# A four-layer transformer stack on one core: idle transposes and a new order of steps in the prologue

## What was changed

TensorE gets two new runs of transposes of the identity, 50 ahead of the turn of the first tokens and 26 between the query and key products and `restack`; their result, in a bank that `restack` overwrites, is read by nobody. The selectors are built in two halves: the first before the first norm, the second after the turn. The sine moves behind the splitting of the parts and its exponential behind the query copies. The first half of the value products moves behind the first key copy, the second half behind the scores of unit 1, and VectorE's copies of both behind the maxima of units 1 and 2. The key banks are renumbered to suit. The norm of the second sequence starts three ticks later, and its turn and products two ticks later.

```diff
-def plan_qkv(t, s, l, second=6, late=4):
+def plan_qkv(t, s, l, second=6, values=((2, 3), (4, 5))):
...
-    at(t + 2, "pe", "v", s, l, 0)
-    at(t + 3, "v", "v", s, l, 0)
-    at(t + late, "pe", "v", s, l, 1)
-    at(t + late + 1, "v", "v", s, l, 1)
+    for i, (product, copy) in enumerate(values):
+        at(t + product, "pe", "v", s, l, i)
+        at(t + copy, "v", "v", s, l, i)
...
-    [(-1, norm(0), 1), (6, qkv0, 1), (24, norm(0), 2)],
+    [(2, norm(0), 1), (8, qkv0, 1), (24, norm(0), 2)],
...
 plan_norm(-20, 0, 0)
 at(-14, "v", "setup_scale")
-qkv0(-14, 0, 13, 8)
-at(-12, "v", "selectors")
-at(-12, "a", "setup_sin")
+at(-21, "v", "selectors", 0)
+at(-15, "pe", "idle_turns", 50)
+qkv0(-14, 0, 13, ((6, 12), (12, 13)))
+at(-12, "v", "selectors", 1)
+at(-8, "pe", "idle_turns", 26)
+at(-7, "a", "setup_sin")
+at(-5, "a", "setup_exp")
 for _e in ("pe", "v", "a"):
     at(-6, _e, "restack")
...
-        early_k_bank = [ctx_bank, dense_bank[2], dense_bank[0], dense_bank[1]]
+        early_k_bank = [dense_bank[1], dense_bank[0], ctx_bank, dense_bank[2]]
...
             def v_rows(s, l, i):
                 if ATT[s, l] == 0:
                     pe.wait_ge(load_v, 16 * LOADS_V)
-                    if i:
-                        pe.wait_ge(early_k_done, 4)
+                    pe.wait_ge(early_k_done, i + 1)
...
             def restack():
 
                 pe.wait_ge(lo_done, 2)
-                pe.wait_ge(v_done, 2)
                 pe.wait_ge(select_done, 2 * len(PAIRS))
...
+            def idle_turns(n):
+
+                for _ in range(n):
+                    pe.transpose(early_q_bank[0][:, 0:P], ident[:], ident[:])
```

More of the change, by code:

```diff
@@ L153, in plan_out, with qkv0 @@
         at(t + i + 1, "v", "residual", s, l, i)
-def qkv0(t, s, second=6, late=4):
+def qkv0(t, s, *places):
     plan_turn(t, s, 0)
-    plan_qkv(t + 3, s, 0, second, late)
+    plan_qkv(t + 3, s, 0, *places)
 def block0(t, s):
@@ L926, in setup_sin, with setup_exp @@
                 act.activation(sin_t[:, 14:16, :], sin_t[:, 12:14, :], ACT.Sin).then_inc(setup_a, 1)
+            def setup_exp():
                 act.wait_ge(setup_a, 1)
@@ L931, in _ @@
             do = {"feature_half": feature_half, "stack": lambda s, l, c: stack(act, s, l, c), "hi": hi, "mid": mid, "gelu": gelu, "down": down, "expert": expert,
-                  "store": store, "restack": restack, "setup_sin": setup_sin}
+                  "store": store, "restack": restack, "setup_sin": setup_sin, "setup_exp": setup_exp}
             act.dma_start(xy[0][:, 2:4, :], T["x"][0].rearrange("(t p) d -> p t d", p=P)[:, 2:4, :]).then_inc(x_in[0], 16)
@@ L980, in setup_scale, with selectors @@
                 assert n_setup[0] == SETUP_SCALE
[L982 to L986, removed]
+            def selectors(side):
+                if side == 0:
+                    v.wait_ge(consts, CONST_IDENT)
+                    link(v.memset(select, 0.0))
+                    link(v.tensor_reduce(ident32, ident[:].rearrange("p (g c) -> p c g", c=32), AX_X, ALU.add))
                 for r, parts_of in enumerate(PAIRS):
-                    for side, x in enumerate(parts_of):
-                        v.tensor_copy(select[:, :, 3 * side + x, r * DH:(r + 1) * DH],
-                                      ident32.rearrange("p (e d) -> p e d", e=2)).then_inc(select_done, 1)
+                    v.tensor_copy(select[:, :, 3 * side + parts_of[side], r * DH:(r + 1) * DH],
+                                  ident32.rearrange("p (e d) -> p e d", e=2)).then_inc(select_done, 1)
             def restack():
@@ L1462, in _ @@
             do = {"turn_tokens": turn_tokens, "qk": qk, "v": v_rows, "project": project, "hidden": hidden,
-                  "ff_out": ff_out, "turn_expert": turn_expert, "down": down, "expert": expert, "up": up, "setup": setup, "restack": restack}
+                  "ff_out": ff_out, "turn_expert": turn_expert, "down": down, "expert": expert, "up": up, "setup": setup, "restack": restack, "idle_turns": idle_turns}
             pe.wait_ge(consts, 2)
```

## The program it belongs to

```python
# L0, for x of shape (4, 512, 256), 16 heads of 16
h = layernorm(x, gamma1, beta1)
Q, K, V = (split_heads(h @ W + b) for W, b in ((Wq, bq), (Wk, bk), (Wv, bv)))
attn = softmax(where(causal, Q @ K.T / sqrt(16), -inf))
x1 = x + merge_heads(attn @ V) @ Wo + bo
x2 = x1 + gelu(layernorm(x1, gamma2, beta2) @ W1 + b1) @ W2 + b2
x = x + gate_score * (x2 - x)
# L1: adapter with an expert chosen by itok_B_0_15, then layernorm
# L2: feed-forward with weights chosen by itok_B_0_7, then layernorm
# L3: scale and shift from silu(sin/cos(timestep)) @ W_ada; attention with
#     fside bias and mask; feed-forward
emb = silu(concat([sin(e), cos(e)])) @ W_ada + b_ada     # sin of setup_sin
```

## Where the time went without the edit

| | before |
|---|---|
| median of 3 runs | 1150.39 us (1149.09 to 1150.68) |
| profiled execution, its own time | 1148.26 us |
| profiled execution, span | 1146.2 us |
| TensorE busy (matmul) | 1001.6 us, 87% |
| VectorE busy | 703.7 us, 61% |
| ScalarE busy | 694.9 us, 61% |
| GpSimd busy | 235.7 us, 21% |
| chain that ended last | TensorE 54%, VectorE 19%, ScalarE 16%, issue 10%, DMA 0% |
| granted TensorE clock, mean | 0.979 |

### Its profile

One profiled execution on the slowest core, in us unless ns is written; L12 is line 12 of the kernel. 1 busy time (PEld: TensorE's weight loads), 2 busy tenths in 40 slices (PEclk: granted clock), 3 DMA queues, 4 the chain that ended last, 5 costly groups with the idle time before them and its releaser, 6 DMA issues.

```text
span 1146.2 us, 22123 instructions
## 1 busy us (share of the span) xinstructions
PE 1001.6 (87%) x7746; PEld 663.6 (58%) x7834; DVE 703.7 (61%) x1964; ACT 694.9 (61%) x1608; POOL 235.7 (21%) x362
## 2 busy tenths in 40 slices
PE   4878889798889898899789899899897999899868
PEld 3445556455546566466556476566574657657545
DVE  5668773745855747945772757746738764764750
ACT  3556665673765765675665757676656775675731
POOL 8300020000320240530040000630720170080000
PEclk9889999998999999999999999999999999999989
DMA  6878425115162454854735128667385487944500
GB/s 170 222 161 199 75 74 111 39 47 102 36 140 75 90 174 129 187 200 125 143 94 113 38 93 182 206 179 195 113 204 171 139 204 234 230 138 174 176 1 18
DMA packets 118351, 154.78 MB, mean 135 GB/s; under 512 B 12956, under 2 KB 80924, under 8 KB 118244
## 3 DMA queue, kind: packets, MB, share of 16 engines
q1 hardware_dynamic: 113636, 147.04, 48.3%
q0 software_dynamic: 1936, 3.97, 1.3%
q10 hardware_dynamic: 2672, 2.36, 0.6%
HBM read 134.47 MB, written 18.88 MB: 134 GB/s over the span
## 4 chain that ended last, share of the span: by engine, by line
PE 54%; DVE 19%; ACT 16%; issue 10%; DMA 0%; DVEq 0%; ACTq 0%
PE bank L1337 15%; PE bank L1326 9%; PE bank L1433 8%; PE bank L1288 5%; PE bank L1447 5%; PE bank L1412 3%; DVE mrow L1169 3%; DVE bias L1178 3%; ACT gT L901 3%; ACT bias L854 3%; PE bank L1302 2%; ACT prob L851 2%; PE bank L1312 2%; ACT L901 2%; ACT pT L862 2%
## 5 line engine op out<-in xcount | busy, mean ns | idle before, releaser
L854 ACT ACTIVATE bias<-bias,mrow 128x512 f32<-128x512 f32 x256 | 184.0, 719 | 191.6 <-DVE mrow L1178 189.5
L1178 DVE CUSTOM_DVE_ANT_0 bias<-bank,bias 128x512 f32<-128x512 f32 x256 | 175.5, 687 | 195.9 <-PE bank L1412 91.6
L851 ACT ACTIVATE prob<-bank,mrow 128x128 f32<-128x128 f32 (+3 forms) x256 | 134.9, 528 | 194.6 <-DVE mrow L1169 193.1
L1169 DVE TENSOR_REDUCE mrow<-bank 128x1 f32<-128x128 f32 (+3 forms) x256 | 124.1, 486 | 169.0 <-PE bank L1418 167.8
L1433 PE MATMUL bank<-ident,bias 128*128 128x128 f32 x1024 | 157.5, 277 | 37.4 <-ACT pT L862 29.5
L1433 PEld LDWEIGHTS bank<-ident,bias 128*128 128x128 f32 x1024 | 122.2, 142 | 111.3 <-ACT bias L854 56.8
L1326 PE MATMUL bank<-hT,w 128*128 128x512 f32 x384 | 181.7, 604 | 1.3 <-ACT hT L878 1.0
L1412 PE MATMUL bank<-ks,qs 128*128 128x512 bf16 (+3 forms) x425 | 143.5, 338 | 40.1 <-ACT prob L851 34.5
L1337 PE MATMUL bank<-w,gT 128*128 128x256 f32 x768 | 174.3, 381 | 0.0
L1337 PEld LDWEIGHTS bank<-w,gT 128*128 128x128 f32 x768 | 142.5, 190 | 20.2 <-issue 2.7
L821 POOL TENSOR_TENSOR bias<-bias,negmask 128x256 f32<-128x256 f32 x180 | 118.4, 690 | 127.0 <-DMA bias<-in_fside_Bx16xSxS 124.7
(11 more groups left out here) (157 smaller groups left out, 1136.5 us busy)
## 6 DMA issues: line engine op xcount, KB each, us to landing
bias<-in_fside_Bx16xSxS SPq DMA_DIRECT2D x128, 512.0 KB, 4.3
w<-in_L_cond_W SPq DMA_DIRECT2D x16, 1024.0 KB, 5.4
qs<-q_parts SPq DMA_DIRECT2D x30, 384.0 KB, 10.4
ks<-k_parts SPq DMA_DIRECT2D x30, 384.0 KB, 12.0
q_parts<-parts SPq DMA_DIRECT2D x80, 128.0 KB
k_parts<-parts SPq DMA_DIRECT2D x48, 128.0 KB
w<-in_L_cond_Wi SPq DMA_DIRECT2D x4, 1024.0 KB, 4.9
w<-in_L_cond_Wo SPq DMA_DIRECT2D x4, 1024.0 KB, 5.6
```

The lines of the kernel that those rows point to most:

```text
L851: act.activation(prob_of(U), score_bank[U % 2][:, 0:n], ACT.Exp, bias=mrow[:, U % ROW_RING:U % ROW_RING + 1], accum_out=rsum[:, U % ROW_RI ...
L854: act.activation(prob_of(U), prob_of(U), ACT.Exp, scale=-1.0, bias=mrow[:, U % ROW_RING:U % ROW_RING + 1], accum_out=rsum[:, U % ROW_RING: ...
L1169: v.tensor_reduce(m, score_bank[U % 2][:, 0:n], AX_X, ALU.max, negate=True).then_inc(max_done, 1)
L1178: v.tensor_tensor_reduce(out=prob_of(U), in0=score_bank[U % 2][:], in1=prob_of(U), scale=-1.0, scalar=3e38, op0=ALU.add, op1=ALU.min, accu ...
```

## Forecast, written ahead of the run

The prediction took the prologue's serial chain to the first row maximum (30.63 us) as the bound: minus 2.3, 0.5, 1.0 and 3.6 make 7.4 us earlier, 2.2 given back, net minus 5.2: 1145.2 us, range 1141.8 to 1148.8.

## On the chip

Change in run time: -1.0%.

The kernel after takes 1138.73 us (median of 4 runs, 1137.82 to 1140.13) beside 1150.54 us (1149.09 to 1151.49) for the kernel before on the same chip: a ratio of 0.990, 95% interval 0.9882 to 0.9917, 11.8 us less. The forecast was 1145.2 us, 1141.8 to 1148.8.

A forecast was written before the change was run, and what follows sets the result against it.

The forecast's parts named there:

- An earlier start should reach the end nearly whole: Chain after the prologue's first row maximum: through TensorE, VectorE and ScalarE without DMA, so nearly all the lead would last.
- First term: Prologue's query and key products: idle transposes raise the clock in time, 6.09 us becomes about 3.8, minus 2.3 us.
- Second and third term: Prologue: value copy and product no longer precede low parts, minus 1.0 us; value product hides behind key copies, minus 3.6.
- 0.5 us for the turn: Prologue: the end of the turn of the first tokens gains some 0.5 us.
- Given back in the first units: plus 2.2: First attention units: second value product (1.7 us), two value copies (1.5) and statistics, partly overlapped, cost 2.2 us.
- net minus 5.2: Whole kernel: first maximum 7.4 us earlier, less 2.2 us given back, leaves a gain of 5.2 us.

## Looking back

### Why the forecast was wrong: a term was missing, and it was half of the gain

The change made the kernel 11.8 us faster, 1150.54 to 1138.73, where 5.2 were forecast. Its main cause is two gains of about the same size that nearly add up: the rebuilt prologue, and the two ticks by which the turn and products of the second sequence were moved. With the second sequence back at its old ticks the rest of the change gave 1144.33 us beside 1149.59 (ratio 0.9957). With the new ticks alone the kernel before fell from 1150.94 to 1142.73 (ratio 0.9937). 0.43% and 0.63% make 1.06%, and the whole change measured 1.0%. Below, the lead is how much earlier than in the kernel before an attention unit reaches its row maximum.

- **"An earlier start should reach the end nearly whole", since DMA had no share of the chain that ended last**: right in outcome. The lead is 7.67 us at the first maximum and 10.02 at unit 72, and the profiled span is 10.4 us shorter (1146.2 to 1135.8). The reason given did not hold: in the kernel after the chain runs through SyncE's list and the DMAs from 17.5 to 55.9 us. From unit 17 to unit 22 this kernel took 13.48 us, where the five other kernels with the new ticks, which come to these units later, took 10.54 or 10.55. So some 2.9 us of the lead were lost there to a wait for stores and the fall of the clock behind it.
- **First term, the clock under the query and key products, minus 2.3**: right in size. Four records of the query product took 1.96 us instead of 3.75, and without the idle transposes 3.75 again. What the forecast left out is that the sine had to move for it to count. With only the sine put back, ScalarE began the first split of the products at 16.36 us instead of 13.67, and the first maximum was 1.6 us later.
- **Second and third term, the value products out of the way, minus 1.0 and 3.6**: right at the first maximum. With the first term and 0.5 us for the turn the forecast was 7.4 us earlier, measured 7.7 (30.55 to 22.88). With the values put back alone the first maximum came 5.8 us later, 1.7 of it through a low clock under one value product. The move's worth in time is not shown: 1139.61 us with the values back, 1138.73 without.
- **"Given back in the first units: plus 2.2"**, for the moved value products, their copies and statistics: near in size only by luck. With the second sequence at its old ticks the lead fell from 7.57 us at the first maximum to 4.83 at unit 22, 2.7 us back, but only 0.8 of it by unit 8. The largest piece, 1.7 us, went between units 17 and 18, where ScalarE waited for stores and TensorE stood for 3.18 us behind it.
- **The sum, "net minus 5.2"**: here the forecast failed. It had no term for the second sequence's turn and products, moved from tick 6 to 8; they stood in the diff and were counted as nothing. In the traces they are worth 5.2 us at unit 22 (leads of 9.99 against 4.83). Putting back only the norm's tick cost nothing (1137.98 us), so it is the turn and the products. For the rest of the change alone 5.2 us was right: it measured 5.3 (1149.59 to 1144.33).

Why two ticks are worth so much is shown in part. Ahead of the second sequence's query product TensorE waits much for the other engines (busy for 3.01 of 5.5 us, from 30 to 35.5 us, in the kernel after with old ticks), and in every trace with the old ticks and no filling this product met the low clock: 3.65 us in the kernel before, 3.75 in the kernel after with old ticks. In all six traces with the new ticks it came after the clock had returned and took 1.94 to 1.98 us. On the kernel before, the new ticks took TensorE's busy time from unit 8 to unit 24 from 28.03 to 24.54 us and its idle time from 5.72 to 3.65. Where the prologue is also short, the units reach something else: ScalarE's first split of the second sequence's last products must wait until the first sequence's parts have been stored. With the old ticks TensorE stood for 3.18 us behind that, in the kernel after for 1.54, and in the five other kernels with the new ticks ScalarE did not wait. Filling TensorE's pauses with transposes at the old ticks gave the product its high clock back, but ScalarE's wait grew from 2.27 to 3.17 us, and 0.8 us of lead was left of it at unit 22. Putting those stores ahead of another load in SyncE's list did not shorten the wait. So how the 5.2 us divide between the clock, this wait and the order of the steps on the rebuilt prologue stays open; that the ticks of the products cause them does not.

### What to carry to other kernels

A moved tick in a diff is a term of the sum even where no work is added: look at the granted clock and the waits at the old and the new place of the largest products. A lead at the first unit is not yet a gain: with the value products put back alone it was 5.8 us smaller there, 4.8 at unit 17 and only 1.8 at unit 22. What took the rest was not the moved work but the next limit, a wait for stores and the fall of the clock behind it, which among the kernels with the new ticks only the one with the earliest units met. So when a prologue gets shorter, look at what else must be done by then, DMA queues above all, and look at the chain again after the change. Work moved off one engine counts only if the next engine's list lets it: here the sine stood ahead of ScalarE's split of the products and had to move too.

### What the runs showed of the hardware

- Transposes alone bring the clock up. Nothing but transposes ran on TensorE from 1.53 us to the first products, first 50 of the identity: up to 4.1 us they began 0.21 us apart, from 4.4 us on 0.11. The products behind them took 1.96 us for four records, at the 2.4 GHz level; without the 50, 3.75, at 1.2 GHz. The Trainium skill, "TensorE: Matmul & The Clock Gate", Part 4 (PE-mode transpose), says that the high state does not engage for the transpose mode, which would have made the transposes useless. The trace of this fp32 kernel disagrees, and the measurement decides; it lists the transposes as matmuls and does not show whether that mode was on.
- The clock falls without a long pause. Ahead of its first fall in the kernel after, TensorE was busy for 1.68 of 3.5 us, and its longest pause was 1.19 us (stretch and its length in us, busy time of TensorE, its weight loads, VectorE, ScalarE and GpSimd, granted clock, DMA share, GB/s):

```profile
22.60:28.10 5.50, 5.50 (x27) 3.44 (x27) 4.08 (x16) 2.62 (x12) 5.50 (x9) 1.00 0.85 216
28.10:31.60 3.50, 1.68 (x11) 0.74 (x9) 2.94 (x14) 1.90 (x9) 3.50 (x7) 1.00 0.87 203
...
33.00:40.00 7.00, 6.42 (x34) 4.12 (x35) 5.04 (x14) 4.00 (x17) 2.80 (x5) 0.61 1.02 194
```

- Runs of one program differ, and the granted clock with them: the kernel before took 1146.13 us at a mean granted clock of 0.981 and 1152.27 at 0.972. Differences of 1 to 2 us between single runs carry no verdict, which is why the leads above are read from unit to unit; they too come from one trace of each kernel.
- The granted clock of a stretch reads 1.00 until the first change is recorded, though the first four product records of the kernel before took 3.75 us; there the length of the records tells the level (four of them took 1.88 us later).
